# A two-layer graph network: gate sums as extra columns, a pipelined middle, and the first norm made by VectorE

## The chip, the cores and the metric

One core of a Trainium2 chip. The engines are TensorE (PE), VectorE (DVE), ScalarE (ACT), GpSimd (POOL) and SyncE (SP). Each has its own instruction stream, and they meet at semaphores. SP, ACT and POOL also issue transfers. The metric is the device time of one execution in microseconds (us), as the median over runs.

## The reference

There are 3125 nodes of 256 features, and 53125 edges (source, target, weight), sorted by target and with one loop per node. All of it is in fp32.

```
h = relu(layernorm(x))
q, k, v = h Wq' + bq, h Wk' + bk, h Wv' + bv          # 4 heads of 64
e = q[src] . k[dst] / 8 per head; sa = softmax of e over the edges of a target
rst = segment_sum(sa * v[src], dst)
skip = h Wskip' + bskip
g = sigmoid([skip, rst, skip - rst] Wgate' + bgate)    # one number per node
r = g * skip + (1 - g) * rst
x = x + prelu(layernorm(r) * ln_w + ln_b)
h = relu(layernorm(x))
agg = segment_sum(h[src] * edge_weight, dst) / max(degree, 1)
out = x + [agg, h] W' + b
```

## The kernel before

The nodes are NT = 25 tiles of 128 rows. The edges are 416 tiles of 128, worked off in STEPS = 440 steps, 20 steps (U) to a chunk. The program has four blocks, one after the other, with every engine waiting for all at a block's end.

**Stage 0, projections (0 to 126 us).** Per node tile T, PE turns the normed h (L406) and multiplies it by the weights (L423): 512 columns for q and v, then 257 for k and one gate column. DVE adds the biases (L558 for q and v into `qv_out`, L561 for k into `kx`, L562 for the gate column) and SP stores `qv_out` to the DRAM table `qv_tab`, 2048 bytes a row. `pairs(body, [...])` puts one function that builds edge tables behind each body. `turn_gate` (L539 to L548) makes the gate column of the weights; the first tile's k matmuls wait for it.

**Stage 1, attention (126 to 718 us).** Per step, POOL gathers 128 rows of `qv_tab` by the edges' sources (L658, one indirect DMA, into a ring of 36 steps). PE turns one-hot tiles (L756) and spreads k to the edges (L767), DVE multiplies by q (L875) and reduces (L882), ACT takes the exponential and scales v by it (L719, four operations of 64 columns; every few steps DVE does it), PE sums the edge tile into its node tile (L781, 256 columns of v, 4 of the softmax's denominator and 1 of the degree), and DVE adds the sum to `acc` (L956). `fade_open` rescales an open node tile when the running maximum moves.

**Middle (718.8 to 840.8 us).** PE makes skip for all 25 tiles first, two matmuls a tile by the skip weights (L1246) and one by a row of ones for the bias (L1247), and ACT copies each out of PSUM into `xs` (L1207). DVE meanwhile divides `acc` by the denominator (L1080), multiplies each tile by the gate weights with an accumulator (L1082, 25 dots of 256), and finishes the gate (L1089 to L1091) behind ACT's exponential (L1209); ACT scales `acc` by 1 - g (L1168). Then the tiles go in five groups (`BOUNDS`): DVE mixes in g * skip (L1113), takes mean and variance (L1096, L1099); ACT makes the square root (L1173) and norms each tile (`norm_rows`, L1179); DVE applies ln_w and ln_b (`affine`, L1121 and L1122); ACT does relu (L1184); DVE puts prelu onto x (L1127, L1129) and takes the second mean and variance; ACT makes h2 (L1190); PE turns it (L1265), ACT copies it (L1198), PE multiplies by the first half of W (L1278), ACT or DVE takes y out of PSUM (L1071), SP stores it to `y_tab` (L1299).

**Stage 3, second aggregation (840.8 to 1344 us).** 383 edge tiles are gathered by POOL from `y_tab` (L1346). In the other 33, every 12th (`EVERY`), PE picks the rows itself from y held in SBUF, by 25 matmuls of 512 columns in five pieces of five (L1442) against one-hots that ACT makes (L1380, L1381). PE sums all edge tiles (L1463), DVE adds them to the result (L1514). In between, once a node tile, PE turns the tile's own rows (`turn_own`, L1421), ACT copies them (L1395), and PE multiplies them by the second half of W and adds the bias (L1429, L1430).

Orders are written out by hand, engine by engine. Each engine works in that order, and waits on semaphores.

## Time and profile before

| what | before |
|---|---|
| runs (median; lowest to highest) | 1344.42 us; 1339.45 to 1377.34 |
| the profiled execution, its own time | 1346.33 us |
| its span in the trace | 1344.4 us |
| PE busy | 1163.9 us (87%) |
| DVE busy | 1068.3 us (79%) |
| ACT busy | 889.8 us (66%) |
| POOL busy | 813.9 us (61%) |
| gathers L658 / L1346 | 440 of 971 ns / 383 of 981 ns |

A busy time counts what an engine spent in its instructions. It is an average over four blocks that have different limits, and it leaves out POOL's time between two gathers. The span is what the trace covers; the execution's own time is 1.9 us longer.

### The profile page before, as it was taken

The page shows a single profiled execution, that of the slowest core. Times are in us where ns is not written, and L with a number is a line of the kernel's source. Part 1 is how long each engine was busy: PE and PEld are TensorE (multiplying, and loading weights), DVE is VectorE, ACT ScalarE, POOL GpSimd, SP SyncE. Part 2 cuts the span into 40 slices and gives each one's busy share as a digit, 9 for nine tenths or more (in the row PEclk, how much of TensorE's full clock was granted, in tenths as well). Part 3 has the DMA queues.
Part 4 walks back from the last instruction along what each step waited for, and adds up shares of the span by engine and source line. Part 5 has one row for each costly group of instructions (what it writes and reads, how often), then busy time and mean ns, then how long its engine had stood idle before and what let it go on. Part 6 is the DMA issues. An engine that isn't in the chain of part 4 may idle for free. (4 is left out here: it accounts for less than half of the span.)

```text
span 1344.4 us, 22219 instructions
## 1 busy us (share of the span) xinstructions
PE 1163.9 (87%) x5153; PEld 868.7 (65%) x5153; DVE 1068.3 (79%) x2596; ACT 889.8 (66%) x2652; POOL 813.9 (61%) x857
## 2 busy tenths in 40 slices
PE   5887799999999999999989627699999999999986
PEld 3444577777777777777765325477777777777763
DVE  4554689999999999999987596777777777777677
ACT  2121399899899899899892656466666666666550
POOL 3001777777777777777730000777777777777775
PEclk8899799999999999999999858699999999999999
DMA  6113777777777777777760002333333333333335
GB/s 189 47 64 103 209 201 208 205 210 207 208 206 205 207 210 205 208 207 209 205 207 24 0 8 90 85 106 109 110 107 112 106 108 111 110 109 108 110 107 172
DMA packets 78562, 192.02 MB, mean 143 GB/s; under 512 B 15683, under 2 KB 34276, under 8 KB 78438
## 3 DMA queue, kind: packets, MB, share of 16 engines
q0 software_dynamic: 54096, 166.24, 43.3%
q1 hardware_dynamic: 20832, 21.15, 5.0%
q10 hardware_dynamic: 3510, 3.20, 0.7%
q8 instruction: 50, 0.82, 0.3%
q14 instruction: 74, 0.61, 0.1%
HBM read 177.50 MB, written 13.03 MB: 142 GB/s over the span
## 5 line engine op out<-in xcount | busy, mean ns | idle before, releaser
L658 POOL DMA_INDIRECT ring<-qv_tab,v_src x440 | 427.2, 971 | 243.3 <-POOLq L221 109.6
L1346 POOL DMA_INDIRECT y_ring<-y_tab,e_idx x383 | 375.9, 981 | 270.0 <-POOLq L1056 153.6
L719 ACT ACTIVATE ring<-ring 128x64 f32<-128x64 f32 x1720 | 430.0, 334 | 0.0
L1514 DVE SCALAR_TENSOR_TENSOR kx<-bank,rdeg,kx 128x256 f32 x440 | 212.7, 483 | 116.2 <-PE bank L1463 109.3
L767 PE MATMUL bank<-kx,hotT 128*128 x880 | 240.9, 399 | 41.6 <-ACT hotT L676 41.6
L1463 PE MATMUL bank<-y_ring,hot 128*128 x880 | 240.2, 393 | 37.9 <-SPq L1369 21.7
L781 PE MATMUL bank<-ring,hot 128*128 128x261 f32 x880 | 257.0, 391 | 3.0 <-DVE acc L956 2.7
L1442 PE MATMUL bank<-y_parts,src_hot 128*128 128x512 f32 x825 | 248.0, 431 | 9.5 <-ACT src_hot L1381 9.2
L767 PEld LDWEIGHTS bank<-kx,hotT 128*128 128x128 f32 x880 | 164.4, 195 | 97.1 <-issue 76.7
L1463 PEld LDWEIGHTS bank<-y_ring,hot 128*128 128x128 f32 x880 | 160.5, 191 | 89.6 <-issue 66.2
L956 DVE TENSOR_TENSOR acc<-acc,bank 128x261 f32 x440 | 183.9, 418 | 10.5 <-PE bank L781 6.5
L1442 PEld LDWEIGHTS bank<-y_parts,src_hot 128*128 128x128 f32 x825 | 154.8, 190 | 46.5 <-ACT src_hot L1381 17.1
L1380 ACT ACTIVATE src_hot<-src_off,piece_id 128x640 fp32r<-128x640 f32 x165 | 136.6, 828 | 68.6 <-PE bank L1442 59.3
L781 PEld LDWEIGHTS bank<-ring,hot 128*128 128x128 f32 x880 | 151.6, 191 | 31.2 <-issue 8.8
L875 DVE TENSOR_TENSOR ring<-ring,bank 128x512 f32<-128x512 f32 x220 | 148.0, 680 | 15.7 <-DMA ring<-qv_tab,v_src 8.2
L1474 DVE TENSOR_SCALAR hot<-iota_f,v_loc,v_wgt 128x128 f32<-128x128 f32 x440 | 157.3, 361 | 1.2 <-issue 1.2
L1381 ACT ACTIVATE src_hot<-src_hot,ones 128x640 fp32r<-128x640 f32 x165 | 137.0, 830 | 5.4
L882 DVE TENSOR_REDUCE score<-ring 128x16 f32<-128x1024 f32 x110 | 133.3, 1212 | 0.8
L676 ACT COPY hotT<-bank 128x512 f32<-128x512 f32 x110 | 63.3, 575 | 82.2 <-PE bank L756 82.2
L866 DVE TENSOR_TENSOR hot<-iota_f,v_loc 128x512 f32<-128x512 f32 x110 | 75.0, 682 | 0.0
L756 PE MATMUL bank<-ident,hot 128*128 128x128 f32 x440 | 67.9, 278 | 7.6 <-DVE hot L866 7.6
L423 PE MATMUL bank<-wT,xs 128*128 128x512 f32 (+1 forms) x200 | 70.6, 497 | 0.0
(244 smaller groups left out, 989.4 us busy)
## 6 DMA issues: line engine op xcount, KB each, us to landing
ring<-qv_tab,v_src POOLq DMA_INDIRECT x440, 3.7
qv_tab<-qv_out SPq DMA_DIRECT2D x25, 256.0 KB, 2.0
y_ring<-y_tab,e_idx POOLq DMA_INDIRECT x383, 2.8
y_tab<-acc SPq DMA_DIRECT2D x12, 256.0 KB, 2.2
out_dram<-kx ACTq DMA_DIRECT2D x24, 128.0 KB
xs<-in_x_dram SPq DMA_DIRECT2D x4, 640.0 KB, 14.6
kx<-in_x_dram SPq DMA_DIRECT2D x4, 640.0 KB
src_i<-in_src_dram SPq DMA_DIRECT2D x33, 64.0 KB, 3.0
```

The source lines that it names most:

```text
L658: pool.indirect_dma_start(one_step(r, 0, 2 * D), None, qv_tab, bass.IndirectOffsetOnAxis(ap=v_src[:, r:r + 1], axis=0)).then_inc(got[r % R ...
L719: A.activation(part, part, ACT.Copy, scale=one_step(r, EX + h, EX + h + 1)).then_inc(scaled, 1)
L767: mm = T_.matmul(spread_bank[n % 3][:, (u % 2) * D:(u % 2 + 1) * D], hotT[:, g % 2, u, :], kx[:, bass.ds(tiles[(g * Q + u) % U], 1), :], s ...
L781: T_.matmul(sum_bank[r % 3][:, 0:DEG + 1], hot_of(r), one_step(r, D, D + DEG + 1), start=True, stop=True).then_inc(sums_done, 1)
L875: V.tensor_tensor(qs, qs, spread_bank[n % 3][:, :].rearrange("p (u d) -> p u d", u=2), ALU.mult).then_inc(qk_used, 1)
L956: V.tensor_tensor(a, a, sum_bank[r % 3][:, 0:DEG + 1], ALU.add).then_inc(sums_added, 1)
L1346: pool.indirect_dma_start(y_ring[:, e % RH, :], None, y_tab, bass.IndirectOffsetOnAxis(ap=e_idx[:, e:e + 1], axis=0)).then_inc(y_got[e % R ...
L1381: A.activation(src_hot[:, n % 2, :, :], src_hot[:, n % 2, :, :], ACT.Relu, bias=ones[:, 0:1], scale=-1.0).then_inc(src_hot_ready, 1)
L1442: last = T_.matmul(bank[5][:, 0:2 * D], src_hot[:, n % 2, j, :], y_parts[:, T, :], start=(T == 0), stop=(T == NT - 1))
L1463: T_.matmul(bank[r % SB][:, 0:D], hot[:, r % HR, :], y_ring[:, bass.ds(places[r % LOADED], 1), :], start=True, stop=True).then_inc(sums_do ...
L1474: V.tensor_scalar(hot[:, r % HR, :], iota_f[:, 0:P], v_loc[:, r:r + 1], v_wgt[:, r:r + 1], ALU.is_equal, ALU.mult).then_inc(hot_ready, 1)
L1514: V.scalar_tensor_tensor(row, bank[r % SB][:, 0:D], rdeg[:, bass.ds(tiles[r % U], 1)], row, ALU.mult, ALU.add).then_inc(sums_added, 1)
```

## The change

- **Gate by columns.** Where before DVE dotted `acc` with the gate weights, stage 0 now multiplies v's weights by the gate weights, head by head, and PE makes 4 more columns a tile (k's matmuls have 261 columns in place of 257). Each head of v is stored as 65 columns, the last its gate part: a row of `qv_tab` is 516 numbers (2064 bytes). Gather, scaling, sums (265 columns), the add to `acc` and `fade_open` are wider by those. `gates()` makes all 25 tiles' gates at once.
- **Biases in bf16.** `split_biases`, a twelfth function between the bodies, cuts bskip and b1 into three bf16 parts each. One bf16 matmul of three rows of ones adds them up, in place of the fp32 matmul.
- **Pipelined middle.** PE makes skip for one group ahead, `mix` reads it in PSUM, `weigh` divides a group ahead, and all goes in place in `xs`. BOUNDS is 0, 6, 12, 18, 22, 25.
- **First norm and its affine on DVE.** `affine` is two `scalar_tensor_tensor` a tile: (r - mean) * ln_w, then times rstd plus ln_b. `norm_rows` on ACT is gone.
- **h2 stays turned in `xs`.** `turn_own` and its copy are gone, `multiply_own` reads `xs`.
- EVERY is 11: 36 edge tiles are picked by PE, 380 gathered. The step tables are 16 bits wide.

```
+    HW = DH + 1
+    VW = HEADS * HW
+    ROW = D + VW
...
-        KW = D + 1
+        KW = D + 1 + HEADS
...
                     dve.wait_ge(weights_copied, 6)
                     for c in range(2):
                         last = V.scalar_tensor_tensor(dot[:, c, :], wskT[:, c, :], 1.0, gate_u[:, :], ALU.mult, ALU.mult,
                                                       accum_out=wT[:, c, 3 * D:3 * D + 1])
-                    last.then_inc(gate_turned, 1)
+                    V.tensor_tensor(dot[:, 3:5, :], wT[:, :, D:2 * D], gate_w[:, :].unsqueeze(1).to_broadcast([P, 2, D]), ALU.mult)
                     dve.wait_ge(bias_in, 64)
+                    f(V.tensor_tensor(dot[:, 5, :], bias[:, D:2 * D], gate_w[:, :], ALU.mult))
...
+
+                def split_biases():
+
+                    dve.wait_ge(small_in, 64)
+                    f(V.tensor_copy(bias_piece[:, 0, :, :], bias_in3[:, :, :]))
+                    f(V.tensor_tensor(bias_rest[:, 0, :, :], bias_in3[:, :, :], bias_piece[:, 0, :, :], ALU.subtract))
+                    f(V.tensor_copy(bias_piece[:, 1, :, :], bias_rest[:, 0, :, :]))
+                    f(V.tensor_tensor(bias_piece[:, 2, :, :], bias_rest[:, 0, :, :], bias_piece[:, 1, :, :], ALU.subtract))
+                    f(V.tensor_scalar(bias_rest[:, 1, :, :], bias_piece[:, 0, :, :], ident[0:3, 0:1], None, ALU.mult))
+                    f(V.scalar_tensor_tensor(bias_rest[:, 0, :, :], bias_piece[:, 1, :, :], ident[0:3, 1:2], bias_rest[:, 1, :, :], ALU.mult, ALU.add))
+                    V.scalar_tensor_tensor(bias_parts[:, :, :], bias_piece[:, 2, :, :], ident[0:3, 2:3], bias_rest[:, 0, :, :], ALU.mult, ALU.add)
+                    f(V.tensor_copy(ones_b[:, :], ones[0:3, :]))
...
                     dve.wait_ge(rows_stored[b], i * 16 + 16)
-                    V.tensor_tensor(qv_out[:, b, :], bank[2 + 2 * b][:, :], bias[:, 0:2 * D], ALU.add).then_inc(rows_ready, 1)
+                    V.tensor_tensor(qv_out[:, b, 0:D], bank[2 + 2 * b][:, 0:D], bias[:, 0:D], ALU.add)
+                    V.tensor_tensor(qv_out[:, b, D:ROW].rearrange("p (h w) -> p h w", h=HEADS)[:, :, 0:DH],
+                                    bank[2 + 2 * b][:, D:2 * D].rearrange("p (h d) -> p h d", h=HEADS),
+                                    bias[:, D:2 * D].rearrange("p (h d) -> p h d", h=HEADS), ALU.add)
...
                     dve.wait_ge(proj_done, T * 2 + 2)
+                    V.tensor_tensor(qv_out[:, b, D:ROW].rearrange("p (h w) -> p h w", h=HEADS)[:, :, DH],
+                                    bank[3 + 2 * b][:, D + 1:D + 1 + HEADS], gate_off[:, :], ALU.add).then_inc(rows_ready, 1)
...
-                    pool.indirect_dma_start(one_step(r, 0, 2 * D), None, qv_tab,
+                    pool.indirect_dma_start(one_step(r, 0, ROW), None, qv_tab,
...
                     for h in range(HEADS):
-                        part = one_step(r, D + h * DH, D + (h + 1) * DH)
+                        part = one_step(r, D + h * HW, D + (h + 1) * HW)
...
-        BOUNDS = [0, 6, 12, 18, 23, NT]
+        BOUNDS = [0, 6, 12, 18, 22, NT]
...
-        BY_DVE = FIRST[LAST - 2]
+        BY_DVE = FIRST[LAST - 1]
...
+            def skip_at(T):
+                return bank[T // 2 % 3][:, T % 2 * D:(T % 2 + 1) * D]
...
+                def gates():
+                    f(V.tensor_scalar(rden[:, :, :], acc[:, :, DEN:DEN + HEADS], 1e-30, None, ALU.max))
+                    f(V.reciprocal(rden[:, :, :], rden[:, :, :]))
+                    f(V.tensor_tensor(gate_part[:, :, :], by_head(acc, 0, NT)[:, :, :, DH], rden[:, :, :], ALU.mult))
+                    f(V.tensor_reduce(zz[:, :], gate_part[:, :, :], AX.X, ALU.add))
+                    V.scalar_tensor_tensor(zz[:, :], zz[:, :], bg[:, 0:1], zs[:, :], ALU.add, ALU.add).then_inc(z_ready, 1)
...
+                    dve.wait_ge(e_ready, 1)
+                    f(V.tensor_scalar(t_b[:, :], zz[:, :], 1.0, None, ALU.add))
+                    f(V.reciprocal(t_b[:, :], t_b[:, :]))
+                    f(V.tensor_scalar(zz[:, :], t_b[:, :], -1.0, 1.0, ALU.mult, ALU.add))
+                    f(V.tensor_tensor(rden[:, :, :], rden[:, :, :], zz[:, :].unsqueeze(2).to_broadcast([P, NT, HEADS]), ALU.mult))
...
                 def mix(g):
                     lo, hi = GROUPS[g]
+                    dve.wait_ge(weighed, g + 1)
                     for T in range(lo, hi):
-                        dve.wait_ge(skip_kept, T + 1)
-                        dve.wait_ge(faded, T + 1)
-                        last = V.scalar_tensor_tensor(tile_of(acc, T), tile_of(xs, T), zz[:, T:T + 1], tile_of(acc, T), ALU.mult, ALU.add)
-                    f(last)
-                    center_of(acc, g, centered1)
+                        dve.wait_ge(skip_done, min(T // 2 * 2 + 2, NT))
+                        last = V.scalar_tensor_tensor(xs[:, T, :].rearrange("p (h d) -> p h d", h=HEADS),
+                                                      skip_at(T).rearrange("p (h d) -> p h d", h=HEADS), t_b[:, T:T + 1],
+                                                      acc[:, T, 0:VW].rearrange("p (h w) -> p h w", h=HEADS)[:, :, 0:DH], ALU.mult, ALU.add)
+                        last.then_inc(skip_used, 1)
...
                 def affine(g):
                     lo, hi = GROUPS[g]
-                    rows = acc[:, lo:hi, 0:D]
-                    dve.wait_ge(normed, hi)
-                    f(V.tensor_tensor(rows, rows, lnw[:, :].unsqueeze(1).to_broadcast([P, hi - lo, D]), ALU.mult))
-                    V.tensor_tensor(rows, rows, lnb[:, :].unsqueeze(1).to_broadcast([P, hi - lo, D]), ALU.add).then_inc(affine_ready, 1)
+                    for T in range(lo, hi):
+                        last = V.scalar_tensor_tensor(xs[:, T, :], xs[:, T, :], center[:, T, 0:1], lnw[:, :], ALU.subtract, ALU.mult)
+                    f(last)
+                    dve.wait_ge(rooted1, g + 1)
+                    f(V.reciprocal(rstd[:, lo:hi], t_a[:, lo:hi]))
+                    for T in range(lo, hi):
+                        last = V.scalar_tensor_tensor(xs[:, T, :], xs[:, T, :], rstd[:, T:T + 1], lnb[:, :], ALU.mult, ALU.add)
+                    last.then_inc(affine_ready, 1)
...
+                def weigh(g):
+                    lo, hi = GROUPS[g]
+                    sums = by_head(acc, lo, hi)[:, :, :, 0:DH]
+                    V.tensor_tensor(sums, sums, rden[:, lo:hi, :].unsqueeze(3).to_broadcast([P, hi - lo, HEADS, DH]), ALU.mult).then_inc(weighed, 1)
+
+                gates()
+                weigh(0)
+                for g in range(LAST + 2):
+                    if g <= LAST:
+                        mix(g)
+                    if g >= 2:
+                        norm_of(g - 2, rooted2, norm2_ready)
+                    if g <= LAST:
+                        center_of(xs, g, centered1)
+                    if g == 1:
+                        dve.wait_ge(vecs_in, 32)
                     if g >= 1:
                         affine(g - 1)
-                    norm_of(g, rooted1, norm1_ready)
-                    if g >= 2:
-                        norm_of(g - 2, rooted2, norm2_ready)
+                    if g < LAST:
+                        weigh(g + 1)
                     if g >= 1:
...
-                def norm_rows(g):
-                    lo, hi = GROUPS[g]
-                    act.wait_ge(norm1_ready, g + 1)
-                    for T in range(lo, hi):
-                        A.activation(tile_of(acc, T), tile_of(acc, T), ACT.Identity, bias=shift[:, T:T + 1], scale=rstd[:, T:T + 1]).then_inc(normed, 1)
...
-                for T in range(NT):
-                    if T >= 6:
-                        pe.wait_ge(skip_kept, T - 5)
-                    for c in range(2):
-                        T_.matmul(bank[T % 6][:, 0:D], xs[:, T, c * P:(c + 1) * P], wskT[:, c, :], start=(c == 0), stop=False)
-                    T_.matmul(bank[T % 6][:, 0:D], ones[0:1, :], bsk[0:1, :], start=False, stop=True).then_inc(skip_done, 1)
...
+                def skip_rows(g):
+                    for T in range(*GROUPS[g]):
+                        if T >= 6:
+                            pe.wait_ge(skip_used, min(T // 2 * 2 - 4, NT))
+                        for c in range(2):
+                            T_.matmul(skip_at(T), xs[:, T, c * P:(c + 1) * P], wskT[:, c, :], start=(c == 0), stop=False)
+                        T_.matmul(skip_at(T), ones_b[:, :], bias_parts[:, 0, :], start=False, stop=True).then_inc(skip_done, 1)
...
+                skip_rows(0)
...
+                    last.then_inc(w1_turned, 1)
+                pe.wait_ge(w1_copied, 2)
+                for g in range(LAST + 3):
+                    if g < LAST:
+                        skip_rows(g + 1)
+                    if g >= 2:
+                        turn_rows(g - 2)
+                        multiply_rows(g - 2)
...
-        EVERY = 12
+        EVERY = 11
...
-                        last = T_.transpose(bank[6][:, c * P:(c + 1) * P], xs[:, T, c * P:(c + 1) * P], ident[:, :])
...
                 def multiply_own(T):
-                    pe.wait_ge(own_copied, T + 1)
                     if T >= 1:
                         pe.wait_ge(own_added, T)
                     for c in range(2):
-                        T_.matmul(bank[7][:, 0:D], ownT[:, c, :], w1T[:, 2 + c, :], start=(c == 0), stop=False)
-                    T_.matmul(bank[7][:, 0:D], ones[0:1, :], b1s[0:1, :], start=False, stop=True).then_inc(own_done, 1)
```

The order of the instructions, first of **DVE in the middle**, one steady group of six tiles. Names are out<-in by buffer, then the shape and how many stand in a row. Before:

```order
L1113 SCALAR_TENSOR_TENSOR acc<-xs,zz,acc 128x256 x6
L1096 BN_STATS stats<-acc 128x6 x6
L1099 BN_AGGR center<-stats 128x2 x6
L1121 TENSOR_TENSOR acc<-acc,lnw 128x6x256
L1122 TENSOR_TENSOR acc<-acc,lnb 128x6x256
L1105 RECIPROCAL rstd<-t_a 128x6
L1106 SCALAR_TENSOR_TENSOR shift<-center,rstd 128x6
L1105 RECIPROCAL rstd<-t_a 128x6
L1106 SCALAR_TENSOR_TENSOR shift<-center,rstd 128x6
L1127 SCALAR_TENSOR_TENSOR kx<-acc,pa,kx 128x1536
L1129 SCALAR_TENSOR_TENSOR kx<-xs,one_less,kx 128x1536
L1096 BN_STATS stats<-kx 128x6 x6
```

The change:

```order
L1147 SCALAR_TENSOR_TENSOR xs<-bank,t_b,acc 128x256 x6
L1139 RECIPROCAL rstd<-t_a 128x6
L1140 SCALAR_TENSOR_TENSOR shift<-center,rstd 128x6
L1129 BN_STATS stats<-xs 128x6 x6
L1132 BN_AGGR center<-stats 128x2 x6
L1155 SCALAR_TENSOR_TENSOR xs<-xs,center,lnw 128x256 x6
L1158 RECIPROCAL rstd<-t_a 128x6
L1160 SCALAR_TENSOR_TENSOR xs<-xs,rstd,lnb 128x256 x6
L1174 TENSOR_TENSOR acc<-acc,rden 128x4x4x64
L1166 SCALAR_TENSOR_TENSOR kx<-xs,pa,kx 128x1536
L1168 SCALAR_TENSOR_TENSOR kx<-acc,one_less,kx 128x1536
L1129 BN_STATS stats<-kx 128x6 x6
```

Mix reads `bank` (PSUM) in place of `xs`. The two wide affine operations became six small ones each, `weigh` (L1174) stands inside the group, and `norm_of` has only the second norm left.

**PE in the middle**, where skip ends and the first turned rows begin. Before:

```order
L1246 MATMUL bank<-wskT,xs 128x256 x2
L1247 MATMUL bank<-bsk,ones 128x256
L1252 MATMUL bank<-ident,w1nat 128x128 x8
L1265 MATMUL bank<-ident,xs 128x128 x12
L1278 MATMUL bank<-w1T,hT 128x256 x12
```

The change:

```order
L1268 MATMUL bank<-ident,xs 128x128 x12
L1281 MATMUL bank<-w1T,xs 128x256 x12
L1257 MATMUL bank<-wskT,xs 128x256 x2
L1258 MATMUL bank<-bias_parts,ones_b 128x256
L1257 MATMUL bank<-wskT,xs 128x256 x2
L1258 MATMUL bank<-bias_parts,ones_b 128x256
L1257 MATMUL bank<-wskT,xs 128x256 x2
L1258 MATMUL bank<-bias_parts,ones_b 128x256
L1268 MATMUL bank<-ident,xs 128x128 x12
L1281 MATMUL bank<-w1T,xs 128x256 x12
```

Before, all 25 skips stood ahead of the turn of W1 and of the first group. Now the last group's three skips stand between the first and the second group's turned rows.

**PE in stage 3**, around one node tile's own rows. Before:

```order
L1463 MATMUL bank<-y_ring,hot 128x256
L1421 MATMUL bank<-ident,xs 128x128 x2
L1462 REGISTER_ALU
L1463 ISA
L1463 MATMUL bank<-y_ring,hot 128x256
L1442 MATMUL bank<-y_parts,src_hot 128x512 x5
...
L1463 MATMUL bank<-y_ring,hot 128x256
L1429 MATMUL bank<-w1T,ownT 128x256 x2
L1430 MATMUL bank<-b1s,ones 128x256
L1462 REGISTER_ALU
L1463 ISA
L1463 MATMUL bank<-y_ring,hot 128x256
```

The change:

```order
L1457 ISA
L1457 MATMUL bank<-y_ring,hot 128x256
L1425 MATMUL bank<-w1T,xs 128x256 x2
L1426 MATMUL bank<-bias_parts,ones_b 128x256
L1456 REGISTER_ALU
L1457 ISA
L1457 MATMUL bank<-y_ring,hot 128x256
```

The two transposes of L1421 are gone. The own multiply stands where it stood.

## Rows read from the trace of the kernel before

**Rows 1.** Windows: stretch, length, busy us (x count) PE, PEld, DVE, ACT, POOL; PEclk, DMA share, GB/s.

```profile
200.00:300.00 100.00, 93.44 (x471) 72.98 (x471) 95.59 (x205) 90.59 (x375) 75.93 (x80) 1.00 0.73 208
740.00:760.00 20.00, 20.00 (x73) 11.67 (x72) 7.52 (x30) 10.31 (x29) 0.00 (x0) 1.00 0.00 1
760.00:780.00 20.00, 2.01 (x12) 1.15 (x10) 18.66 (x50) 14.25 (x30) 0.00 (x0) 0.65 0.00 0
1000.00:1100.00 100.00, 95.78 (x413) 75.23 (x414) 75.06 (x199) 63.19 (x86) 75.97 (x79) 1.00 0.39 109
```

**Rows 2.** Timeline, DVE, stage 0: start, us, engine, line, what, count, [idle before <-releaser].

```profile
15.76 0.43 DVE L548 SCALAR_TENSOR_TENSOR dot<-bias,gate_u 128x256 f32<-128x256 f32 x1 [3.16 <-DMA bias<-in_L_gnn_bskip_dram]
...
109.12 0.69 DVE L558 TENSOR_TENSOR qv_out<-bank,bias 128x512 f32<-128x512 f32 x1 [1.39 <-PE bank L423]
```

**Rows 3.** Timeline, PE, stage 0.

```profile
26.55 1.90 PE L355 MATMUL bank<-below,ones 104*128 104x24 f32 x8 [7.68 <-DVE below L473]
```

**Rows 4.** Page, costliest groups: count, busy us, mean ns, idle before and releaser.

```profile
L658 POOL DMA_INDIRECT ring<-qv_tab,v_src x440 | 427.2, 971 | 243.3 <-POOLq L221 109.6
...
L781 PE MATMUL bank<-ring,hot 128*128 128x261 f32 x880 | 257.0, 391 | 3.0 <-DVE acc L956 2.7
...
L956 DVE TENSOR_TENSOR acc<-acc,bank 128x261 f32 x440 | 183.9, 418 | 10.5 <-PE bank L781 6.5
```

**Rows 5.** Waits of POOL, 172 to 700 us: total, times, longest.

```profile
POOL ring L658 <- issue: 73.7, 242, 0.3
POOL ring L658 <- PE bank L781: 49.7, 163, 0.3
```

**Rows 6.** DMA, 300 to 400 us: queue with packets, MB, share; issue with median us to landing.

```profile
q0 software_dynamic: 6267, 20.53, 71.5%
...
ring<-qv_tab,v_src POOLq DMA_INDIRECT x79, 3.8
```

**Rows 7.** DMA, 1000 to 1100 us.

```profile
q0 software_dynamic: 3781, 10.34, 36.4%
```

**Rows 8.** Timeline, PE, the middle.

```profile
718.82 1.10 PE L1246 MATMUL bank<-wskT,xs 128*128 128x256 f32 x4 [1.41 <-PEq L638]
...
720.48 1.13 PE L1246 MATMUL bank<-wskT,xs 128*128 128x256 f32 x4
...
794.58 2.99 PE L1265 MATMUL bank<-ident,xs 128*128 128x128 f32 x12 [32.56 <-ACT xs L1190]
```

**Rows 9.** Timeline, DVE, the middle.

```profile
739.63 0.17 DVE L1089 TENSOR_SCALAR zz<-zz 128x6 f32<-128x6 f32 x1 [5.38 <-ACT zz L1209]
...
780.48 2.43 DVE L1113 SCALAR_TENSOR_TENSOR acc<-xs,zz,acc 128x256 f32<-128x256 f32 x6
782.95 2.06 DVE L1096 BATCH_NORM_STATS2 stats<-acc 128x6 f32<-128x256 f32 x6
...
785.46 1.73 DVE L1121 TENSOR_TENSOR acc<-acc,lnw 128x1536 f32<-128x1536 f32 x1
...
789.50 1.81 DVE L1127 SCALAR_TENSOR_TENSOR kx<-acc,pa,kx 128x1536 f32<-128x1536 f32 x1
...
827.20 1.88 DVE L1071 COPY acc<-bank 128x512 f32<-128x512 f32 x3
...
840.76 0.23 DVE L1494 TENSOR_SCALAR piece_id<-node_id 128x5 f32<-128x5 f32 x1 [2.52 <-PEq L1056]
```

**Rows 10.** Lines of ACT, 718.8 to 840.7 us: count, busy us, mean ns, idle before.

```profile
L1179 ACT ACTIVATE acc<-acc,shift,rstd 128x256 f32<-128x256 f32 x25 | 12.8, 585 | 0.0
```

**Rows 11.** Timeline, POOL, the last gather.

```profile
1332.66 0.94 POOL L1346 DMA_INDIRECT y_ring<-y_tab,e_idx  x1 [0.30 <-PE bank L1463]
```

**Rows 12.** Timeline, PE, stage 3.

```profile
1299.89 0.38 PE L1421 MATMUL bank<-ident,xs 128*128 128x128 f32 x2
...
1300.79 1.50 PE L1442 MATMUL bank<-y_parts,src_hot 128*128 128x512 f32 x5
...
1319.68 0.69 PE L1430 MATMUL bank<-b1s,ones 1*128 1x256 f32 x2
```

More of the change, by code:

```diff
@@ L1142, in _ @@
-                for g in range(LAST + 1):
-                    mix(g)
-                    if g == 0:
-                        gate(LAST)
-                        dve.wait_ge(vecs_in, 48)
+                def weigh(g):
[4 more added lines that the diff above has]
+                weigh(0)
@@ L1163, in _ @@
             def _(act):
-                def fade_rows(g):
-                    lo, hi = GROUPS[g]
-                    act.wait_ge(gate_ready, g + 1)
-                    for T in range(lo, hi):
-                        A.activation(tile_of(acc, T), tile_of(acc, T), ACT.Copy, scale=zc[:, T:T + 1]).then_inc(faded, 1)
                 def root(g, centered, rooted):
@@ L1189, in h2_rows @@
                     for T in range(lo, hi):
-                        A.activation(tile_of(xs, T), tile_of(kx, T), ACT.Relu, bias=shift[:, T:T + 1], scale=rstd[:, T:T + 1]).then_inc(h2_ready, 1)
+                        A.activation(xs[:, T, :], kx[:, T, :], ACT.Relu, bias=shift[:, T:T + 1], scale=rstd[:, T:T + 1]).then_inc(h2_ready, 1)
                 def copies(g):
@@ L1213, in _, with keeps @@
-                fade_rows(LAST)
+                        A.copy(xs[:, lo:hi, :].rearrange("p n d -> p (n d)"), bank[3 + k % 2][:, 0:(hi - lo) * D]).then_inc(h2T_ready, 1)
+                def keeps(g):
+                    for j in range(len(TWOS[g])):
+                        keep_y(act, A.copy, FIRST[g] + j, y_kept)
+                act.wait_ge(z_ready, 1)
+                A.activation(zz[:, :], zz[:, :], ACT.Exp, scale=-1.0).then_inc(e_ready, 1)
+                for k in range(2):
+                    act.wait_ge(w1_turned, k + 1)
+                    A.copy(w1T[:, 2 * k:2 * k + 2, :], bank[6 + k][:, :].rearrange("p (k d) -> p k d", k=2)).then_inc(w1_copied, 1)
@@ L1335, in gnn_kernel @@
             src_in = [sem("pe_src_in0"), sem("pe_src_in1")]
-            own_turned, own_copied, own_done, own_added = [sem("own_" + n) for n in "turned copied done added".split()]
+            own_done, own_added = [sem("own_" + n) for n in "done added".split()]
             @block.gpsimd
```

195 lines of the change are left out of this document (69 added, 126 removed).

## Prediction, made before the changed kernel had run

> **What bounds the kernel now.** I read the windows first, then each block's timeline and waits. The four blocks follow one another, so each is asked for its own bound.
>
> In stage 1 DVE is the bound: 95.6 us busy of 100, against PE's 93.4 and ACT's 90.6 [rows 1]. POOL's gathers come next: 0.97 us each [rows 4] and never over 0.3 us between two [rows 5], which is 1.25 to 1.27 a step beside 1.27 us of DVE. So two engines stand within 2% of each other, and PE close behind. In stage 3 PE is the bound at 95.8 us of 100 [rows 1], with POOL again gathering without a pause: 0.98 and 0.30 us, the last gather at 1332.7 [rows 11]. In stage 0's second half DVE waits 1.39 us a tile for PE [rows 2], so PE is the bound.
>
> The middle takes 121.9 us, from 718.82 [rows 8] to 840.76 [rows 9], and it is badly overlapped. Until 760 PE is busy without a break (20.0 of 20 us) and DVE 7.5 of 20; after 760 DVE is busy 18.7 of 20 and PE 2.0 [rows 1]. The two halves hardly overlap: DVE waits 5.38 us for an exponential whose place in ACT's list is behind skip copies [rows 9], and PE's first turned rows come after 32.56 us idle [rows 8]. The granted clock is 0.65 by then [rows 1].
>
> **The change, part by part.**
>
> *Stage 0.* split_biases adds eight operations on DVE, seven of 512 columns, at one body. At most they take 7 x 0.69 us, the price of L558 [rows 2], plus some 0.2, 5.0; as their data lie in SBUF and part of it is 16 bits wide, I take 4.1, a choice. The 1.39 us of wait hides that much; 2.7 comes late, of which PE's other bank hides little: +2.3. The split of L558 into two operations of half the width, and one small one, adds about 0.4 us a tile, hidden in the 1.39 except where DVE is the late one: +0.5. Four more columns of 257 are 0.3 for all tiles; the last row's store now waits for k's matmuls, +0.4. turn_gate's additions are about 2 us at the head. There DVE already waits 3.16 us for a bias [rows 2], and what it delays is ahead of PE's own 7.68 us of wait for the edge tables [rows 3]: nothing. If that cover is gone it is +2. **Stage 0: +3.5**, between +1 and +6.
>
> *Stage 1.* Four more columns in the add: 418 ns for 261 [rows 4]. The slope is at most 418/261 = 1.6 ns a column, 6.4 ns a step, 2.8 us for 440; the multiply and fade_open have a few more, rarely. PE's sums get 4 x 391/261 = 6 ns a step and matmul, 2.6 us for 440 where nothing hides it. As DVE has 4% of idle time left I take **+2.3**, between 0 and +3. The gather's instruction on POOL has as many rows as before, so its 971 ns stay. That the transfer of 2064 bytes a row costs no time holds only while it lands in time (rival B): now 71.5% of the DMA engines' time goes to it, 3.8 us from issue to landing [rows 6].
>
> *Middle.* The gates' 25 dots and the skip copies are gone, and skip runs beside DVE's work. What is left is DVE's list. Starts in one group of six [rows 9]: the mix takes 2.47 us (780.48 to 782.95), the statistics 2.51 (to 785.46). `weigh` is like L1121, 1.73. The prelu takes twice about 1.85 (L1127, 1.81 and its start). The new affine has 12 operations like the mix's: 2 x 2.47 = 4.94 (the same form: two tensors and a scalar per row). So mix 2.47, statistics twice 5.02, weigh 1.76, affine 4.94, prelu 3.70, reciprocals and shift 0.5: 18.4 us, and with the small fixed parts of the two short groups 3.12 a tile, 78.0 for 25. To that: the gates, some 14 small operations at 0.17 to 0.3 us, 3.5. The wait for the first skips: a tile takes 1.66 us (718.82 to 720.48 [rows 8]), of which the fp32 bias matmul is 0.63 (0.69 less its overlap with the next [rows 12]) and the two others 1.03. No row shows a bf16 matmul; its bounds are 0 and that 0.63. I take half of one 512-column pass of the picks: 1.50 us for five, 1.35 without the overlap [rows 12], so 0.27 each and 0.135 for 256 columns, as the piece of five is the nearest row with one pass. Six tiles are 7.0 us against 5.3 of DVE: 1.7 of wait, and 2.2 for the second group, behind the turn of W1. At the end 2 us of waits on roots. The tail from DVE's last norm to the next block, 840.76 - 827.20 = 13.6 [rows 9], I take at 12.5, as PE has less queued. Sum 99.9, against 121.9, is -22.0; with half a microsecond for the block's start **-21.5**, between -15 (skips late in every group, a tail of 15) and -26.
>
> *The first norm alone.* Before, the wide affine costs 2 x 1.73 a group of six, 14.4 us for all; the two narrow passes cost 20.6, and a reciprocal replaces a reciprocal and a shift. DVE gets about 5 to 6 us more, all on the path now, and ACT loses 12.8 us [rows 10]. Of these nothing on DVE was waited for in the steady groups, as ACT's order had the norm done before its turn. This part by itself is a loss of some 5 us inside the gain of the middle; what it buys is a shorter chain in the last group (no hand to ACT and back), perhaps 2 us.
>
> *Stage 3.* POOL: three gathers fewer, 3 x 1.28 = -3.8 us, while three more steps are picked. PE: 15 pieces more at 1.35 = +20.2 (rows of five matmuls [rows 12]). Off: the transposes, 0.22 a tile (a 128-column pair [rows 12], its 0.38 less the overlap), and the bias, 0.63 less 0.135: 25 x 0.72 = 17.9. PE net +2.3, at a bound that PE is but POOL ends. **-1**, between -4 (POOL alone) and +4 (PE alone, with what ACT's three more sets of one-hots cost).
>
> **Sum:** +3.5 + 2.3 - 21.5 - 1 = -16.7. The profiled execution took 1346.3 us, 1.9 over the median of the runs; so 1329.6 by it, and 1327.7 against the median. I take **1328**. Its own range adds up the bounds in part: 1316 to 1340.
>
> The difference that a measurement of this kernel can tell from none is about 2%, 26.9 us: faster is below 1317.5, slower above 1371.3.
>
> **Rivals.**
>
> *D, more than the forecast.* The waits for skips vanish (DVE starts late enough), split_biases hides, stage 3 follows POOL: 0 to +1 in stage 0, +1 in stage 1, -26, -4: about -29, 1315. For it: all the bounds on one side are single small covers. Against: they would have to come together. Chance 0.20.
>
> *E, the middle gives little.* PE's work now stands in DVE's groups: skip 7.0 us, turning 12 times 0.11 (the pair of 0.22, below), multiplying 12 times about 0.45 (half a skip pair's 1.03, less), 14 at most of 18.4. After 760 the granted clock was 0.65 with PE mostly idle [rows 1]. At half the clock these 14 are 28, over DVE's 18.4, and PE would be the bound for some groups: four groups 5 us longer are +20, and the change ends near 1346. For it: PE is idle in short stretches in every group. Against: PE is busy 75% in them, and was granted 1.00 in the stretch where it was busy all through. Chance 0.17.
>
> *B, the wider row, slower.* Place: the gather's transfers in stage 1. 79 gathers moved 6267 packets [rows 6]: 80 each, 64 of them of 4096 bytes (20.53 MB / 79 is 260 KB), which is two rows of 2048, and 16 small ones. A row of 2064 bytes doesn't pair within 4096; then 128 packets of data and 16 small ones, 144. The DMA share of 0.715 grows by a factor f; from f = 1.4 on the engines are the bound. Rows of 1024 bytes, in packets of the same size, took 36.4% for 10.34 MB [rows 7], 3.52% a MB against 3.48: the share goes by bytes there, where the packets' size is the same, and no row shows a packet of half the size. Bounds of f: 1.01 (bytes) to 1.8 (packets). A step's transfer is now 0.715 x 1.27 = 0.91 us. At f = 1.6, the middle of 1.4 and 1.8, it is 1.45 us, 0.18 over the step of 1.27: x 440 = +79, **1407**; at 1.5 +40, 1368; at 1.8 +157, 1485. For it: the pairing is in the row. Against: 2 to 4 KB in a packet are large pieces, and the landing time of 3.8 us leaves room before DVE's turn. Chance 0.08.
>
> By the Trainium skill, "DMA: Bandwidth & Descriptors", section "How a descriptor splits into AXI transactions", a piece is fetched in beats of 32 bytes, and one that does not start on a multiple of 256 bytes pays for the bytes before its start. By that rule a row of 2064 bytes at multiples of 2064 is my estimate of 68.5 beats on the mean where 64 were, +7%: share 0.77, the sum unchanged. The same page, "SWDGE vs HWDGE vs iDMA", wants a packet of at most 4096 bytes, which speaks for the unpairing of rival B, but has no price for it. No run here shows either yet.
>
> The change as written does remove its operations (the order shows it), so no chance is kept for its being idle.
>
> **Chances and range.** Forecast 0.55, D 0.20, E 0.17, B 0.08. Below 1317.5 lie some two thirds of D and a tenth of the forecast: faster 0.18. Above 1371.3 lies B from f = 1.5 on: 0.07. Within: 0.75. The range 1309 to 1347 holds the forecast, E and most of D.
>
> **What the next profile would show.** Stage 1's DMA share: 0.72 to 0.80 right, over 0.9 with DVE waiting on the gather is B. Stage 1's length within 3 us of 592. The middle between 96 and 107 us, DVE busy over 85% in it, PE busy beside it with the clock at 1.00; waits of mix on skip in every group would be E. The two new affine passes 2.4 us a group of six each; if they took 3, the middle is 5 us longer. At split_biases, one wait of PE of 2 to 3 us on DVE. Stage 3 of 503 us, ending with POOL's last gather plus 11. The forecast is wrong if stage 3 or stage 1 moves by more than 5 us, for neither was made to.

## The result, and the profile after

The changed kernel takes 1510.14 us in the median of 10 runs (1505.67 to 1513.81), against 1345.62 of the kernel before beside it. The ratio is 1.1245, with a 95% interval of 1.1217 to 1.1274: slower by an eighth, where 1328 was forecast and 1371.3 was the bound of slower. Some runs of the kernel before, and of one made from it, are disturbed and take some 2 to 3% longer (near 1380 us here); the medians of the kernel before count them, the ratios leave them out.

The blocks of the two traces, each from the first instruction of one block to the first of the next (stage 0 ends with the first gather):

| block | before | after | difference | forecast |
|---|---|---|---|---|
| stage 0 | 126.84 | 128.51 | +1.7 | +3.5 |
| stage 1 | 592.0 | 593.6 | +1.6 | +2.3 |
| middle | 121.9 | 101.8 | -20.1 | -21.5 |
| stage 3 | 503.6 | 680.6 | +177.0 | -1 |

Three of four terms came out within the bounds given for them. All the loss is in stage 3. Windows of the changed kernel: stage 1, a stretch of the middle, and stage 3.

```profile
300.00:400.00 100.00, 93.09 (x468) 71.87 (x466) 95.54 (x205) 90.46 (x371) 75.94 (x79) 1.00 0.75 208
...
760.00:780.00 20.00, 16.28 (x63) 12.07 (x62) 19.62 (x57) 8.57 (x17) 0.00 (x0) 0.81 0.00 0
...
823.90:1504.50 680.60, 494.66 (x1905) 382.13 (x1905) 376.89 (x983) 311.97 (x401) 372.46 (x380) 0.86 0.29 82
```

The columns are stretch, length, busy us of PE, PEld, DVE, ACT and POOL, then the granted clock, the DMA share and GB/s. The first line answers to [rows 1]'s 200:300, and the engines' busy times are the same within a half per cent. The second answers to its 760:780: DVE is at least as full as before (19.6 us for 18.7), and PE is now busy beside it, at a granted clock of 0.81 and not 0.65. The third has no row of before; the same window there reads

```profile
840.80:1344.40 503.60, 451.53 (x1905) 347.91 (x1905) 372.20 (x977) 292.57 (x393) 375.87 (x383) 0.97 0.39 111
```

PE is idle for 186 us now and was for 52. The rest of the difference, 43 us, is longer matmuls: the clock granted is 0.86 where it was 0.97. Who PE waits for, its waits in that window, after and then before (total, times, longest):

```profile
PE bank L1457 <- issue: 147.9, 20, 8.5
PE bank L1457 <- SPq L1379: 12.9, 2, 12.7
```

```profile
PE bank L1463 <- SPq L1369: 21.7, 15, 8.1
```

"issue" is idle time in which the engine waits for nothing that the profile shows. The timeline of PE in stage 3 of the changed kernel has its form:

```profile
1013.60 1.51 PE L1438 MATMUL bank<-y_parts,src_hot 128*128 128x512 f32 x5
1014.95 0.59 PE L1457 MATMUL bank<-y_ring,hot 128*128 x2
1022.38 1.22 PE L1457 MATMUL bank<-y_ring,hot 128*128 x2 [6.83 <-issue]
1023.03 2.69 PE L1438 MATMUL bank<-y_parts,src_hot 128*128 128x512 f32 x5
```

There are 21 such stretches, at 868.61, 900.47, 930.89 and so on to 1483.58, each 6.2 to 8.5 us, 155.2 in sum; I call them stalls. Between two of them PE runs 20 steps, and 20 is LOADED: every 20 steps PE's instruction stream has two TENSOR_LOADs, one of twenty numbers of `e_place` and one of `e_count`, into registers that address the next matmuls. The trace has these loads (least, median and longest in ns). Before, then after:

```profile
L1449 PEldq TENSOR_LOAD <-e_place x22: 1357/1359/1368, 840.8 to 1319.7; - x22
```

```profile
L1445 PEldq TENSOR_LOAD <-e_place x22: 4717/4724/4737, 824.0 to 1473.7; - x22
```

`e_count`'s loads have medians of 1.36 and 4.72 us. In the timeline above the two loads start at 1012.5 and 1017.3 and the second ends at 1022.0; PE finishes what it has at 1015.5 and starts again at 1022.38. It is so at all 21: the pair takes 9.5 us from start to end, PE works for 2.1 of them on the mean, and it starts again at most 0.5 us after the end. The only thing that the change did to these loads is the tables' type: U16 where it was I32.

The piece of five behind the stall takes 2.69 us in place of 1.51. The granted clock fell while PE stood still: it is 1.00 in 1010:1015.5, and behind the stall

```profile
1022.40:1029.00 6.60, 6.60 (x21) 5.34 (x21) 2.96 (x7) 1.90 (x3) 2.79 (x3) 0.65 0.14 38
```

GpSimd is held up in turn: where its gathers left at most 0.3 us between them before, its waits in stage 3 now have

```profile
POOL y_ring L1356 <- PE bank L1457: 196.3, 149, 8.7
```

### The profile page after: what moved, and what is told of

The parts are those of the page before. It is cut to its first block and busy times, and to the rows that moved or that the text cites. A ratio compares the mean times of both kernels' runs of the same rounds, so it can differ in the third digit from the quotient of the medians.

```text
span 1504.5 us, 22092 instructions
## 1 busy us (share of the span) xinstructions
PE 1205.2 (80%) x5128; PEld 900.3 (60%) x5128; DVE 1078.1 (72%) x2633; ACT 881.2 (59%) x2584; POOL 812.0 (54%) x854
## 5 line engine op out<-in xcount | busy, mean ns | idle before, releaser
L748 ACT ACTIVATE ring<-ring 128x65 f32<-128x65 f32 x1720 | 431.6, 335 | 0.0
L1457 PE MATMUL bank<-y_ring,hot 128*128 x880 | 261.1, 422 | 165.1 <-issue 147.9
L1390 ACT ACTIVATE src_hot<-src_off,piece_id 128x640 fp32r<-128x640 f32 x180 | 149.4, 830 | 275.4 <-PE bank L1438 227.4
L1457 PEld LDWEIGHTS bank<-y_ring,hot 128*128 128x128 f32 x880 | 178.0, 210 | 216.9 <-issue 183.6
L1438 PE MATMUL bank<-y_parts,src_hot 128*128 128x512 f32 x900 | 289.8, 455 | 9.1 <-DVE y_ring L1486 8.4
L810 PE MATMUL bank<-ring,hot 128*128 128x265 f32 x880 | 260.2, 395 | 3.0 <-DVE acc L985 2.7
L1438 PEld LDWEIGHTS bank<-y_parts,src_hot 128*128 128x128 f32 x900 | 181.2, 204 | 56.6 <-issue 15.5
L985 DVE TENSOR_TENSOR acc<-acc,bank 128x265 f32 x440 | 185.7, 422 | 11.2 <-PE bank L810 6.6
L904 DVE TENSOR_TENSOR ring<-ring,bank 128x512 f32<-128x512 f32 x220 | 147.9, 680 | 15.7 <-DMA ring<-qv_tab,v_src 7.7
L1468 DVE TENSOR_SCALAR hot<-iota_f,v_loc,v_wgt 128x128 f32<-128x128 f32 x440 | 153.8, 352 | 1.2 <-issue 1.2
L1391 ACT ACTIVATE src_hot<-src_hot,ones 128x640 fp32r<-128x640 f32 x180 | 149.5, 830 | 5.9
```

The lines of the kernel that those rows point to most:

```text
L748: A.activation(part, part, ACT.Copy, scale=one_step(r, EX + h, EX + h + 1)).then_inc(scaled, 1)
L810: T_.matmul(sum_bank[r % 3][:, 0:DEG + 1], hot_of(r), one_step(r, D, D + DEG + 1), start=True, stop=True).then_inc(sums_done, 1)
L985: V.tensor_tensor(a, a, sum_bank[r % 3][:, 0:DEG + 1], ALU.add).then_inc(sums_added, 1)
L1390: apart.follow(A.activation(src_hot[:, n % 2, :, :], src_off[:, :, :], ACT.Square, bias=piece_id[:, q:q + 1], scale=-1.0))
L1391: A.activation(src_hot[:, n % 2, :, :], src_hot[:, n % 2, :, :], ACT.Relu, bias=ones[:, 0:1], scale=-1.0).then_inc(src_hot_ready, 1)
L1438: last = T_.matmul(bank[5][:, 0:2 * D], src_hot[:, n % 2, j, :], y_parts[:, T, :], start=(T == 0), stop=(T == NT - 1))
```

## The experiments

All figures of kernels stand beside runs of the kernel before on the same chip. Theory W: a 16-bit table makes the loads in PE's instruction stream slow. Rival R: another of stage 3's edits holds PE up.

### The tables' type alone

```
-        e_place = sb("e_place", [1, STEPS], U16)
-        e_count = sb("e_count", [1, STEPS], U16)
+        e_place = sb("e_place", [1, STEPS], I32)
+        e_count = sb("e_count", [1, STEPS], I32)
```

> The changed kernel with its two step tables (e_place, e_count) 32 bits wide again, all else as changed. Theory W (TensorE's sequencer loads the twenty 16-bit values of each table slowly, and TensorE runs dry for about 7.4 us every 20 steps): the 21 stretches of idle time by issue vanish, stage 3 falls from 681 us to about 503, and the time to 1510 - 178 = 1332 us, 1322 to 1336. Rival R (the picks at every 11th edge tile, or the three-row bf16 matmul, or the own rows read from xs hold TensorE up in stage 3): the stalls stay and the time stays within 10 us of 1510.

Measured: 1332.42 us in 8 runs (1329.02 to 1334.66), ratio 0.9933 (0.9902 to 0.9963). Stage 3 is 504.0 us, and PE's waits in it are

```profile
PE bank L1457 <- SPq L1379: 23.0, 11, 7.6
...
PE bank L1457 <- issue: 1.8, 1, 1.8
```

The waits by issue fell from 147.9 to 1.8 us, and all of PE's idle time in stage 3 from 185.9 to 49.7. The 178 us are the width of these two tables. The loads have not become free, though. A pair takes 2.8 us now, and at 21 pairs PE still stands still for 18.6 us in all, under several names (4.5 us at the last pair, 1.9 at most elsewhere). In the kernel before these waits were 17.8 us.

The other way round, the kernel before with U16 in its two lines:

> The kernel before with its two step tables 16 bits wide, nothing else changed. Theory W: stalls of about 7.4 us every 20 steps in stage 3 here too, 22 loads of two tables: 1345 + 165 = 1510 us, 1490 to 1530. Rival R: 1345 us within 5, since none of the parts it names is in this kernel.

Measured: 1554.29 us in 4 runs (1522.36 to 1558.29), too far apart for a ratio. The lowest is 179 us over the kernel before beside it (1343.24, without its runs near 1380), and inside the 1490 to 1530 of theory W. The trace is of one of the three longer runs. Its middle takes 156.1 us (715.17 to 871.28), 34 over [rows 8, 9], and has no load of the two tables in it. So only stage 3 is read: 682.0 us (871.28 to 1553.3) against 503.6, +178.4, with loads of 4.72 us and 21 stalls, of 6.0 to 8.2 us and 12.5 at the last, every 20 steps. No pick at every 11th tile, no bf16 matmul and no own rows from `xs` are in this kernel: rival R is out.

### One table, and fewer values a load

The changed kernel with `e_count` I32 and `e_place` U16:

> The changed kernel with e_place 16 bits wide and e_count 32. Theory W with a price for each loaded value: half the values are slow, so stalls of about 3.7 us, and 1332 + 89 = 1421 us, 1400 to 1440. If one table alone is the slow one (by its place in memory or by its use in an address), it is 1332 or 1510. Rival R: 1510.

Measured: 1432.02 us (1425.73 to 1433.89), ratio 1.0673 (1.0617 to 1.0728): +100 over both tables at 32 bits, a little more than half of 178. Its 21 stalls are 2.9 to 5.3 us, 4.0 in the mean. A load of `e_place` takes 4.73 us and one of `e_count` 1.36, so each load goes by its own table's type; `e_count` alone at 16 bits was not run, but in the changed kernel its loads take 4.72 like the other's.

The changed kernel with `LOADED = 10`, both tables U16:

> The changed kernel, both tables 16 bits wide, loaded ten values at a time (LOADED 10 in place of 20): twice the loads, as many values. Theory W with a price for each value (7.4 us / 40 = 0.185 us): 43 stalls of about 3.7 us, the same total, 1500 to 1520 us; a little less if the work queued ahead on TensorE's arrays hides a part of each. Theory W with a price for each load instruction (3.7 us each): 43 stalls of 7.4 us, 1510 + 155 = 1665 us.

Measured: 1469.29 us (1466.21 to 1471.46), ratio 1.0943 (1.0878 to 1.1008). Below both numbers: stalls of 2.8 us in the mean, where halves of 7.4 are 3.7. A load of ten values takes 2.39 us and one of twenty 4.72, which is 0.23 us a value and next to nothing for the load itself. A pair of tens is 4.8 us from start to end, and PE works for 2.0 of them, as it does for 2.1 of 9.5. Splitting the loads in two thus hides more: 137 us are left over the kernel with 32-bit tables in place of 178.

The control for it, the same with 32-bit tables:

> The changed kernel with 32-bit tables, loaded ten values at a time: the control for the run with 16-bit tables at ten. If a load of 32-bit values is hidden behind TensorE's queued work, 1332 within 4. If each load has a cost of its own that shows, 44 more loads cost something, 1340 and more.

Measured: 1412.54 us (1411.0 to 1418.62), ratio 1.0518 (1.0484 to 1.0552): not 1332. It is over 1340, as in the expectation's second case, but not for its reason, that every load costs something. I had not expected that 32-bit loads could be slow at all. PE's timeline over some 40 steps, the rows with an idle time of 2 us or more:

```profile
1089.31 0.69 PE L1457 MATMUL bank<-y_ring,hot 128*128 x2 [2.99 <-issue]
1115.46 0.69 PE L1457 MATMUL bank<-y_ring,hot 128*128 x2 [3.01 <-SPq L1379]
```

The stalls are 26 us apart, which is 20 steps and not 10: only every second load stalls so. The loads show it: they take 1.08 and 2.41 us in turn, and counted from the block's start the long ones are those at steps 10, 30, 50. What sets them apart is where they start: 40 bytes a load from the table's first byte, so at 8 modulo 16 bytes, while the loads of steps 0, 20, 40 start at multiples of 16. At twenty values a load, 80 bytes, all are at multiples of 16. The table's first byte itself I take to lie on a multiple of 16; no run shows the address. (The releaser named in the two stalls differs, their length does not.)

### The type, and where a load starts

U16 values in slots of 4 bytes, read with a stride:

```
-        e_place = sb("e_place", [1, STEPS], U16)
+        e_place = sb("e_place", [1, STEPS, 2], U16)
...
+                        ... e_place[0:1, bass.ds(r, LOADED), 0] ...
```

> The changed kernel, both tables still 16 bits wide, but each value in a slot of its own of 4 bytes, so that none starts in the middle of a 4-byte word and twenty span 80 bytes as with 32 bits. If the type (16 bits) makes a loaded value slow, by about 0.2 us against 32 bits, it is 1510 us again, 1495 to 1520. If their packing into 40 bytes does, it is 1332, 1325 to 1340. If only values in the upper half of a word are slow, it is 1332 too.

Measured: 1508.93 us in 2 runs (1508.52 to 1509.34), ratio 1.1220 (1.1186 to 1.1254), with 21 stalls, 155.3 us, and loads of 4.72 us. So it is not the packing: 16-bit values are as slow when each starts a 4-byte word.

The starts moved by 8 bytes, 32-bit tables, twenty values a load:

```
-        e_place = sb("e_place", [1, STEPS], I32)
+        e_place = sb("e_place", [1, STEPS + 2], I32)[:, 2:]
```

> The changed kernel with 32-bit tables, twenty values a load, each table's first value 8 bytes behind a multiple of 32 in place of on it (two unused values ahead of it). Loads then start at 8 modulo 16 bytes always, where they started at 0 modulo 16 always. Theory A (a load of 32-bit values goes by blocks only where it starts on a multiple of 16 bytes, and value by value elsewhere, as the stalls at every second load of the ten-value control suggest): 21 stalls of about 7.4 us as with 16 bits, 1332 + 178 = 1510, 1495 to 1525. Rival C (ten values are the wrong count, or the sequencer's place at steps 10, 30, 50 was bad): 1332 within 4.

Measured: 1508.58 us in 2 runs (1508.57 to 1508.59), ratio 1.1225 (1.1189 to 1.1261). The largest of its waits in stage 3:

```profile
PE bank L1457 <- issue: 148.7, 20, 8.7
```

These are the changed kernel's own stalls, at full size, with 32-bit values; a load takes 4.74 us. The starts moved by 16 bytes:

> The same with each table's first value 16 bytes behind a multiple of 32. Theory A with 16 bytes as the multiple: 1332 within 4. If the multiple were 32, half of the loads would change places and nothing in sum, since 80 bytes a load already alternate between the two: no difference from 1332 either way that a time shows, so this is the control for moved tables: any rise means that moving them costs by itself.

Measured: 1330.92 us in 2 runs (1330.77 to 1331.07), ratio 0.9903 (0.9871 to 0.9935). So moving a table by 16 bytes costs nothing, and moving it by 8 bytes costs 178 us. Of theory A the runs show the dependence on the start, for the loads of this kernel; that a fast load "goes by blocks" is a reading of it and not shown. Of 32-bit starts only 0 and 8 modulo 16 were run, not 4 and 12. Whether 16-bit loads profit from their start can be read from the changed kernel: 40 bytes a load, so half of them start on a multiple of 16, yet every one takes 4.72 us (one 5.54). They don't.

The loads of all these kernels side by side, from their traces; the last column leaves out the block's first pair:

| tables | values a load | start modulo 16 | one load, median us | pair, start to end | PE idle at a pair, mean |
|---|---|---|---|---|---|
| 32 bits, before | 20 | 0 | 1.36 | 2.8 | 0.9 |
| 32 bits | 20 | 0 | 1.36 | 2.8 | 0.9 |
| 32 bits | 20 | 8 | 4.74 | 9.5 | 7.4 |
| 32 bits | 10 | 0 | 1.08 | 2.2 | 0.3 |
| 32 bits | 10 | 8 | 2.41 | 4.9 | 3.1 |
| 16 bits | 20 | 0 and 8 | 4.72 | 9.5 | 7.4 |
| 16 bits | 10 | all | 2.39 | 4.8 | 2.8 |
| 16 and 32 bits | 20 | - | 4.73 and 1.36 | 6.2 | 4.0 |

From ten to twenty values a slow load grows by 0.23 us a value, and a fast one by 0.03, on top of some 0.8 us. In every row with long stalls the idle time is the pair's length less 1.8 to 2.2 us.

### The place of the first norm, and the picks

With 32-bit tables, the norm goes back to ScalarE in the pipelined middle:

```
                 def affine(g):
-                    for T in range(lo, hi):
-                        last = V.scalar_tensor_tensor(xs[:, T, :], xs[:, T, :], center[:, T, 0:1], lnw[:, :], ...)
...
+                    dve.wait_ge(normed, hi)
+                    f(V.tensor_tensor(rows, rows, lnw[:, :].unsqueeze(1).to_broadcast([P, hi - lo, D]), ALU.mult))
+                    V.tensor_tensor(rows, rows, lnb[:, :].unsqueeze(1).to_broadcast([P, hi - lo, D]), ALU.add).then_inc(affine_ready, 1)
```

> The changed kernel with 32-bit tables and, in the pipelined middle, the first norm given back to ScalarE (25 activations) with VectorE's two wide affine operations a group and its reciprocal and shift. My forecast of this part by itself: VectorE has 5 to 6 us less to do, and the last group waits about 2 us more for ScalarE, so this kernel is 3 to 4 us faster than with the norm on VectorE: 1328 against 1332. Rival: ScalarE's norm is late in the short groups or pushes its h2 rows, copies and keeps back, and the kernel is 2 to 8 us slower: 1334 to 1340.

Measured: 1328.25 us (1327.02 to 1332.28), ratio 0.9877 (0.9857 to 0.9898). The middle is 98.1 us (725.83 to 823.95) against 101.9 in the kernel with 32-bit tables, -3.8. The windows of the two middles, the norm on VectorE and then on ScalarE:

```profile
721.30:823.20 101.90, 73.26 (x283) 52.69 (x283) 83.10 (x222) 35.07 (x67) 0.00 (x0) 0.83 0.12 40
```

```profile
725.80:824.00 98.20, 73.97 (x283) 52.70 (x283) 77.64 (x188) 47.50 (x92) 0.00 (x0) 0.83 0.13 42
```

DVE has 5.5 us less to do and ACT 12.4 more. DVE gains 3.8, since ahead of the last group it now waits for ACT's root:

```profile
801.58 0.18 DVE L1140 RECIPROCAL rstd<-t_a 128x4 f32<-128x4 f32 x1 [1.99 <-ACT t_a L1201]
```

Both parts, the norm on ScalarE in four groups and on VectorE in the last:

> The changed kernel with 32-bit tables, the first norm on ScalarE for the first four groups and on VectorE for the last. VectorE's saving of about 0.2 us a tile is kept for 22 of 25 tiles (3.8 us measured in the middle for all), and the 2.0 us wait for ScalarE's root that came ahead of the last group goes back to 0.7: 1 us faster than the norm on ScalarE for all, 1327 to 1329. Rival: the end of the middle hangs on TensorE's last multiplies, as VectorE waits 7.1 us for them there, and the kernel is the same as with the norm on ScalarE within 1 us.

and the kernel with 32-bit tables once more beside it:

> The changed kernel with 32-bit tables once more, beside the mixed one on the same chip: 1330 to 1334, so that the norm's place is compared within one call. By my account of the middle (101.9 us here, 98.1 with ScalarE's norm) it is 3 to 5 us slower than the mixed one.

Measured: 1328.05 us (1323.59 to 1330.5), ratio 0.9880 (0.9853 to 0.9906), and 1333.57 (1330.67 to 1337.28), ratio 0.9929 (0.9905 to 0.9953). The same row in the mixed kernel is

```profile
799.22 0.18 DVE L1140 RECIPROCAL rstd<-t_a 128x4 f32<-128x4 f32 x1 [0.43 <-ACT t_a L1211]
```

and its middle is 96.1 us (725.18 to 821.23), 5.7 less than the 101.8 of the run beside it (721.63 to 823.39); the times differ by 5.5. (Of ten traces with the norm on VectorE nine have a middle of 101.6 to 102.0 us and one of 100.0.) By its middle it is 2.1 us ahead of the norm on ScalarE throughout; by its time it is not told apart from that (0.9880 and 0.9877). It is, with that one, the fastest kernel of this study, 1.2% under the kernel before.

Picks at every 12th edge tile, 32-bit tables, the norm on VectorE:

> The changed kernel with 32-bit tables, and 33 edge tiles picked by TensorE (every 12th) in place of 36. By my sum the two limits stand against each other: if TensorE sets stage 3's length, it loses 15 pieces of 1.35 us and the kernel is up to 20 us faster (1312); if GpSimd's gathers set it, three more cost 3.8 us (1336). I expect 1336, since the saved transposes and bias passes have taken TensorE's load below the gathers'.

Measured: 1332.66 us (1327.88 to 1333.71), ratio 0.9903 (0.9878 to 0.9927), the same as with every 11th. In the traces stage 3 is 505.2 us, against 504.0, 505.2 and 505.5 in three traces with every 11th, so no difference can be told. I had 3.8 us more for it. The last gather does start later, 492.0 us into the block in place of 487.3 to 488.8, about as forecast; but from there to the end it takes 13.2 us in place of 16.5 to 17.7. So GpSimd's last gather alone does not set the stage's end.

## Why the prediction was wrong

**The step that failed** is stage 3's "-1, between -4 and +4". Its account of PE had picks, transposes and bias passes, and no word on the loads between them, although front and diff had the types of the two tables. I had priced e_place and e_count at nothing without writing the price down or naming what covers it. The runs show in its place loads of 4.72 us for 1.36, two every 20 steps: 9.5 us a pair, of which PE works for 2.1, so 7.4 of stall. 21 of these are 155 us, where the same places had 18 before; with 43 us of longer matmuls and 3 us less of other waits that is the 177. PE was busy 95.8 of 100 us there [rows 1], so nothing else could take it up. PE's order has 44 TENSOR_LOADs of the two tables, before and after alike, so a look at the order alone shows no difference; the type is in the diff.

PE had 2.8 us of wait by issue in all of stage 3 before, which looks as if loads were free. They were not: a pair took 2.8 us, and PE stood still at the pairs for 17.8 us in sum, mostly under the names of other engines. The price of 16 bits stood in the trace of before too, where nobody waits for it: ScalarE loads 24 numbers of `tile_end`, a 16-bit table, once.

```profile
L1403 ACTq TENSOR_LOAD <-tile_end x1: 5247/5247/5247, 1314.8 to 1314.8; - x1
```

That is 0.22 us a value. Twice twenty values at this price are 8.7 us a pair, an estimate from before's trace alone that names the loss.

By the Trainium skill, "Runtime: NRT & Kernel Launch", section "Instruction fetch mechanics", a TENSOR_LOAD costs about 200 ns a register, even in bulk; the page speaks of loads that the runtime makes from HBM, and these here read SBUF. The slow loads agree, those of 16 bits and those of 32 bits at 8 modulo 16 bytes (4.72 and 4.74 us for twenty values, 0.24 each). The 32-bit loads that start on a multiple of 16 do not: twenty would be 4 us, and they take 1.36, of which a value is 0.03.

**Rival B**, which held all of the 0.07 for slower, named the right side, and its far end (1485) was near, for a wrong reason. Its test was stage 1's DMA share, and the stretch 300 to 400 us of the changed kernel reads, against [rows 6]:

```profile
q0 software_dynamic: 6263, 20.70, 74.4%
...
ring<-qv_tab,v_src POOLq DMA_INDIRECT x79, 3.8
```

There are as many packets as before, with 20.70 MB in them and not 20.53: by that count two rows of 2064 bytes still share a packet. The share rose by 4% and the landing time not at all, and stage 1 grew by 1.6 us. The prediction's "doesn't pair within 4096" was an inference from one size. The Trainium skill's rule of beats ("DMA: Bandwidth & Descriptors", "How a descriptor splits into AXI transactions"), from which I had estimated 7%, points the right way with a size over the 4% measured.

**Stage 0**, +3.5 forecast, +1.7 found. Over twelve traces with the same stage 0 the first gather starts at 127.7 to 131.5, so one trace is not sharp to 2 us here: +0.8 to +4.7. split_biases came at 84.50 and was done by 89.0: 4.5 us, 4.1 forecast. PE's one wait behind it is 3.03 us at 91.34, put down to ACT and not to DVE. **Stage 1**, +2.3 and +1.6. The add takes 422 ns where it took 418 [rows 4], 1.8 us in 440. The gather is at 974 where it was 971. Over the twelve traces stage 1 is 592.5 to 594.9 us, +0.5 to +3.0.

**Middle**, -21.5 and -20.1. The two narrow passes are 2.46 us a group of six each, my 2.47:

```profile
761.25 2.46 DVE L1155 SCALAR_TENSOR_TENSOR xs<-xs,center,lnw 128x256 f32<-128x256 f32 x6
763.75 0.19 DVE L1158 RECIPROCAL rstd<-t_a 128x6 f32<-128x6 f32 x1
763.98 2.46 DVE L1160 SCALAR_TENSOR_TENSOR xs<-xs,rstd,lnb 128x256 f32<-128x256 f32 x6
```

The wait for skips was 3.2 us in all, 3.9 forecast, and only in the first two groups. The bf16 bias pass takes 0.21 us start to start where I took 0.135. Two signs named for the middle did not come: DVE is busy for 82% of it, not over 85, and the granted clock is 0.83, not 1.00. The term that was off is the tail: 14.8 us from DVE's last norm (809.07) to the next block (823.92), 12.5 forecast. In it DVE waits 6.12 us for PE's multiplies:

```profile
815.35 0.69 DVE L1099 COPY acc<-bank 128x512 f32<-128x512 f32 x1 [6.12 <-PE bank L1281]
```

Rival E did not come: after the second group no mix waited on a skip. Nor did D: the first waits and the tail stayed.

**The norm alone** was forecast as a loss of some 5 us less 2 in the last group. Giving it back to ScalarE gains 3.8 in the middle; giving it back in all groups but the last gains 5.7. So the last group's share is 1.9 us, and both numbers of that paragraph are right by the runs. On this count the title's part of the change is a small loss, in a sum that is a gain.

**The sum without the tables**: the trace with 32-bit tables has a span of 1327.2 us, against 1344.4, -17.2, where I had -16.7. That this agrees to half a microsecond is luck. By the times of many runs it is less, 0.9933 and 0.9929 of the kernel before, some 9 us: the profiled execution of before, 1346.33, lies some 4 us over the mean of its runs without those near 1380, and the profiled one with 32-bit tables, 1329.02, is the fastest of its own, 3 us under their median. Where in the blocks this spread lies is not settled. Stage 3 is 504.0 to 505.5 us in three such traces, +0.4 to +1.9 over before where -1 was forecast: the last gather starts 3 to 5 us earlier in the block (3.8 forecast), and the time behind it grew from 11.8 to 16.5 us and more.

## What to carry to other kernels

An edit of a table's type or place is an edit of every load that reads it: look up the load's own row in the trace and price it on an engine that is the bound (0.23 us a value where it is slow), unless it is seen to be covered, and say by how much. An engine with no wait by issue says only that its loads are hidden, not that they are free. Where many numbers go into registers, keep the table at 32 bits, start it on a multiple of 16 bytes, and make the bytes of one load a multiple of 16 too (20 values of 4 bytes here, not 10).

## What the runs showed of the hardware that I had not expected

- TensorE's register loads: twenty 32-bit values from a start on a multiple of 16 bytes take 1.36 us, and a pair of loads holds TensorE up by 0.9 us in the mean (1332 us in all). From starts at 8 modulo 16 they take 4.74 us, and a pair stalls TensorE by 6.2 to 8.7 us every time (1509). With 16 bits they take 4.72 us at every start that was run (1510), also with 4 bytes a value (1509).
- A slow load costs 0.23 us a value (2.39 us for ten, 4.72 for twenty), a fast one 0.03 and some 0.8 for the load (1.08 and 1.36 us). TensorE works for some 2 us of a pair of slow loads on what it has.
- An indirect gather of 128 rows of 2064 bytes takes as many packets as one of 2048 (6263 and 6267 in 100 us), 3.8 us to landing in both.
- Stalls cost more than their length: 136 us more idle time came with 40 us of longer matmuls (494.7 against 454.3 busy, the clock granted 0.86 against 0.98).
